# One fixed order of the steps on each engine, in place of repeated turns, in a fused three-stage decoder layer

### What does this kernel compute?

```python
# x, ctx: (16, 256, 256) float32
# A: gated scan attention
z = causal_conv4(x @ in_proj_w); x_val, gate, s = z[:, :, :256], silu(z[:, :, 256:512]), z[:, :, -32:]
p_w = exp(clip(scale * s)) * time_weight
re, im, den = cumsum(p_w * poly * cos(phi)), cumsum(p_w * poly * sin(phi)), cumsum(p_w)   # phi = x_val * theta
y = rmsnorm(re / den, im / den) @ [W_re, W_im]
x = layernorm(x + (y * gate) @ out_proj_w)
# B: auto-correlation attention with ctx
corr = irfft(rfft(x @ Wq + bq) * conj(rfft(ctx @ Wk + bk))).mean(head dims)
w, idx = top_k(corr, 5); v = weighted sum of rolls of (ctx @ Wv + bv) by idx, softmax(w)
x = layernorm(x + v @ Wo + bo)
# C: two branches of 8 experts of rank 64
out_br = ((q V) * cumsum(k W) * softmax(gelu(q r1) r2)) U / n_valid
x = layernorm(x + (out_fwd + alpha * out_inv) @ W_O.T)
```

### What does the change do?

No step is added, removed or altered. `turn` and `chunks` are gone, and every engine's stream is one written-out list of all steps of all eight chunks, with its own interleaving. Instructions, buffers and banks stay, and the interleaving of chunks and sublayers (and of the folds) differs. The cores of the lists:

```diff
-def chunks(t, stages):
-    return [t - n if 0 <= t - n < NCHUNK else None for n in range(stages)]
...
@@ SyncE
-            for i in range(3, NCHUNK - 1):
-                load_x(i + 1)
-                load_residual(i)
-                store(i - 3)
-                load_ctx(i)
-            load_residual(NCHUNK - 1)
-            store(NCHUNK - 4)
-            load_ctx(NCHUNK - 1)
-            store(NCHUNK - 3)
+            load_x(4)
+            load_residual(3)
+            store(0)
+            load_ctx(3)
+            load_x(5)
...
@@ TensorE
-            def turn(a, b, c, d):
...
-                b_corr(c)
-                a_sums(b, 6)
...
-                a_sums(b, 7)
...
-                b_wt(c)
...
-                b_wf(c)
...
-                a_transpose(a, 0)
...
-                a_scores(a)
-                c_own(d, 7)
...
-                b_back(c, 0)
...
-                b_out(c, 1)
-                c_out(d, 0)
-                c_out(d, 1)
...
-                c_transpose(c, 0)
...
-                b_transform(b, "xf", 0)
...
-                c_hidden(c, 0)
...
-                a_sums(a, 0)
...
-                b_spectrum(b, "qa")
...
-                c_running(c, 0)
...
-                a_sums(a, 1)
...
-                b_spectrum(b, "vb")
-                c_own(c, 2)
-                c_running(c, 3)
-                a_sums(a, 5)
...
-            for t in range(NCHUNK + 3):
-                turn(*chunks(t, 4))
+            a_squares(0)
...
+            a_transpose(1, 0)
...
+            a_scores(1)
...
+            b_transform(0, "cf", 0)
...
+            b_spectrum(0, "qa")
...
+            b_spectrum(0, "vb")
+            b_corr(0)
+            a_sums(1, 0)
+            b_wt(0)
+            b_wf(0)
+            a_sums(1, 1)
+            a_sums(1, 2)
+            b_back(0, 0)
...
+            b_out(0, 1)
...
+            a_sums(1, 3)
+            c_transpose(0, 0)
...
+            c_hidden(0, 0)
...
+            a_sums(1, 4)
...
+            a_sums(1, 5)
+            c_logits(0)
+            a_sums(1, 6)
+            c_running(0, 0)
+            a_sums(1, 7)
...
+            a_transpose(2, 0)
...
+            c_weights(0)
...
+            c_spread(0, 0)
+            c_running(0, 1)
...
+            a_sums(2, 0)
...
+            c_own(0, 7)
...
+            c_out(0, 0)
+            c_out(0, 1)
+            a_sums(2, 4)
+            b_back(1, 0)
...
+            c_running(5, 1)
...
+            b_corr(6)
...
+            c_own(5, 5)
...
+            a_sums(7, 0)
...
+            a_sums(7, 1)
...
+            c_own(5, 7)
...
+            c_out(5, 0)
+            c_out(5, 1)
+            a_sums(7, 4)
...
+            a_sums(7, 7)
...
+            c_transpose(6, 0)
...
+            c_hidden(6, 0)
...
+            b_transform(7, "xf", 0)
...
+            b_corr(7)
...
+            c_out(6, 0)
+            b_back(7, 0)
...
+            c_out(6, 1)
+            b_out(7, 0)
+            b_out(7, 1)
+            c_transpose(7, 0)
...
+            c_out(7, 1)
@@ ScalarE
...
+            a_angles(0, 3)
+            fold(0)
+            fold(1)
+            fold(2)
+            fold(3)
+            fold(4)
+            a_squares(0, 1)
+            fold(5)
+            fold(6)
+            fold(7)
+            fold(8)
+            fold(9)
+            fold(10)
+            a_angles(0, 4)
+            a_squares(0, 2)
+            a_angles(0, 5)
+            fold(11)
+            fold(12)
+            a_squares(0, 3)
+            a_angles(0, 6)
...
@@ VectorE
...
+            a_moments(1, 1)
+            a_fraction(1, 3)
+            a_scan(1, 1)
+            b_products(0)
+            b_heads(0)
+            a_moments(1, 2)
+            a_fraction(1, 4)
+            b_topk(0)
+            b_weight(0)
+            a_scan(1, 2)
+            a_accumulate(1, 1)
+            b_apply(0)
+            b_mix(0)
+            a_moments(1, 3)
+            a_fraction(1, 5)
+            a_scan(1, 3)
+            a_accumulate(1, 2)
+            a_moments(1, 4)
...
```

More of the change, by code:

```diff
@@ new lines, in _ @@
+            c_running(1, 2)
+            c_spread(1, 2)
+            c_own(1, 2)
+            c_running(1, 3)
+            c_spread(1, 3)
+            c_own(1, 3)
+            c_running(1, 4)
+            c_spread(1, 4)
+            c_own(1, 4)
+            a_sums(3, 1)
+            c_running(1, 5)
+            c_spread(1, 5)
+            b_corr(2)
+            c_own(1, 5)
+            c_running(1, 6)
+            c_spread(1, 6)
+            a_sums(3, 2)
+            b_wt(2)
+            c_own(1, 6)
@@ new lines, in _ @@
+            b_wf(2)
+            c_running(1, 7)
+            c_spread(1, 7)
+            c_own(1, 7)
+            a_sums(3, 3)
+            a_sums(3, 4)
+            c_out(1, 0)
+            c_out(1, 1)
+            a_sums(3, 5)
+            a_sums(3, 6)
+            a_sums(3, 7)
+            a_squares(3)
+            b_back(2, 0)
+            b_back(2, 1)
+            a_factor(3, 0)
+            a_factor(3, 1)
+            b_out(2, 0)
+            b_out(2, 1)
+            a_out(3, 0)
+            a_transpose(4, 0)
@@ new lines, in _ @@
+            c_spread(2, 2)
+            c_own(2, 2)
+            c_running(2, 3)
+            c_spread(2, 3)
+            b_corr(3)
+            a_sums(4, 0)
+            c_own(2, 3)
+            c_running(2, 4)
+            c_spread(2, 4)
+            b_wt(3)
+            c_own(2, 4)
+            b_wf(3)
+            c_running(2, 5)
+            c_spread(2, 5)
+            a_sums(4, 1)
+            a_sums(4, 2)
+            c_own(2, 5)
+            c_running(2, 6)
+            c_spread(2, 6)
+            b_back(3, 0)
@@ new lines, in _ @@
+            c_own(3, 2)
+            c_running(3, 3)
+            a_sums(5, 0)
+            c_spread(3, 3)
+            c_own(3, 3)
+            c_running(3, 4)
+            b_corr(4)
+            a_sums(5, 1)
+            c_spread(3, 4)
+            c_own(3, 4)
+            c_running(3, 5)
+            c_spread(3, 5)
+            c_own(3, 5)
+            c_running(3, 6)
+            c_spread(3, 6)
+            c_own(3, 6)
+            c_running(3, 7)
+            c_spread(3, 7)
+            c_own(3, 7)
@@ new lines, in _ @@
+            b_wt(4)
+            a_sums(5, 2)
+            a_sums(5, 3)
+            b_wf(4)
+            c_out(3, 0)
+            c_out(3, 1)
+            b_back(4, 0)
+            b_back(4, 1)
+            a_sums(5, 4)
+            b_out(4, 0)
+            a_sums(5, 5)
+            a_sums(5, 6)
+            b_out(4, 1)
+            a_sums(5, 7)
+            a_squares(5)
+            b_transform(5, "cf", 0)
+            b_transform(5, "cf", 1)
+            a_factor(5, 0)
+            c_transpose(4, 0)
@@ new lines, in _ @@
+            c_own(4, 2)
+            c_running(4, 3)
+            a_sums(6, 0)
+            a_sums(6, 1)
+            c_spread(4, 3)
+            c_own(4, 3)
+            c_running(4, 4)
+            c_spread(4, 4)
+            c_own(4, 4)
+            c_running(4, 5)
+            c_spread(4, 5)
+            b_corr(5)
+            c_own(4, 5)
+            c_running(4, 6)
+            c_spread(4, 6)
+            a_sums(6, 2)
+            c_own(4, 6)
+            b_wt(5)
+            c_running(4, 7)
@@ new lines, in _ @@
+            c_spread(4, 7)
+            c_own(4, 7)
+            b_wf(5)
+            a_sums(6, 3)
+            c_out(4, 0)
+            c_out(4, 1)
+            b_back(5, 0)
+            b_back(5, 1)
+            a_sums(6, 4)
+            b_out(5, 0)
+            a_sums(6, 5)
+            a_sums(6, 6)
+            b_out(5, 1)
+            a_sums(6, 7)
+            a_squares(6)
+            b_transform(6, "cf", 0)
+            b_transform(6, "cf", 1)
+            a_factor(6, 0)
+            c_transpose(5, 0)
@@ new lines, in _ @@
+            c_hidden(7, 2)
+            c_hidden(7, 3)
+            c_logits(7)
+            c_running(7, 0)
+            c_own(7, 0)
+            c_turn(7)
+            c_weights(7)
+            c_spread(7, 0)
+            c_running(7, 1)
+            c_spread(7, 1)
+            c_own(7, 1)
+            c_running(7, 2)
+            c_spread(7, 2)
+            c_own(7, 2)
+            c_running(7, 3)
+            c_spread(7, 3)
+            c_own(7, 3)
+            c_running(7, 4)
+            c_spread(7, 4)
@@ L1237, in _ @@
-            for t in range(NCHUNK + 3):
-                turn(*chunks(t, 4))
+            a_transpose(0, 0)
+            a_transpose(0, 1)
+            a_scores(0)
+            a_project(0, 0)
+            a_exp(0)
+            a_linear(0, 0)
+            a_project(0, 1)
+            a_angles(0, 0)
+            a_angles(0, 1)
+            a_linear(0, 1)
+            a_project(0, 2)
+            a_project(0, 3)
+            a_gate(0, 0)
+            a_gate(0, 1)
+            a_angles(0, 2)
+            a_squares(0, 0)
@@ new lines, in _ @@
+            fold(13)
+            fold(14)
+            fold(15)
+            fold(16)
+            fold(17)
```

(455 more changed lines are left out.)

1355 lines of the change are left out of this document (1096 added, 259 removed).

### What did one profiled run look like?

How to read it: one execution, slowest core, us unless ns; L and a number is a source line. 1 busy time by engine, 2 the same in 40 slices (tenths; PEclk the granted TensorE clock), 3 DMA queues, 4 the chain that set the end, 5 groups by cost and what they waited for, 6 DMA issues and landing times. The chain is left out here.

```text
span 1075.7 us, 10422 instructions
## 1 busy us (share of the span) xinstructions
PE 960.7 (89%) x3460; PEld 587.8 (55%) x3482; DVE 852.4 (79%) x1459; ACT 471.9 (44%) x736; POOL 45.9 (4%) x64
## 2 busy tenths in 40 slices
PE   2596685889999999999999999999999998998696
PEld 1253352655467545855485547754675467547245
DVE  3769699999997999799989999799979984173232
ACT  1465364268333943285328633583339411410310
POOL 0001000020001000100000000000010001000000
PEclk9799897899999999999999999999999999999789
DMA  7700010010001000010001000100010000000000
GB/s 211 164 1 0 20 39 1 20 39 1 0 21 41 19 1 21 1 59 0 20 1 59 1 0 21 59 1 1 1 52 8 1 1 20 1 0 1 19 1 20
DMA packets 38167, 25.45 MB, mean 24 GB/s; under 512 B 17991, under 2 KB 37474, under 8 KB 38114
## 3 DMA queue, kind: packets, MB, share of 16 engines
q1 hardware_dynamic: 38114, 24.78, 8.0%
HBM read 20.58 MB, written 4.19 MB: 23 GB/s over the span
## 5 line engine op out<-in xcount | busy, mean ns | idle before, releaser
L1462 DVE TENSOR_TENSOR_SCAN sc<-mask,sc 128x1024 f32<-128x1024 bf16 x64 | 146.2, 2284 | 0.1
L585 PE MATMUL ps<-sc,wy 128*128 128x512 f32 x256 | 126.2, 621 | 13.5 <-DVE sc L1462 10.8
L767 PE MATMUL ps<-x2t,mv 128*128 128x512 f32 x256 | 122.5, 601 | 3.2 <-DVE prod L1707 3.1
L758 PE MATMUL ps<-cum,mw 128*128 128x512 f32 x256 | 123.6, 606 | 1.2 <-ACT wparts L1136 1.2
L786 PE MATMUL ps<-up,prod 128*128 128x256 f32 x512 | 115.9, 379 | 0.9 <-DVE prod L1707 0.9
L786 PEld LDWEIGHTS ps<-up,prod 128*128 128x128 f32 x512 | 94.8, 190 | 13.8 <-issue 1.7
L1145 ACT ACTIVATE cs<-ps 128x512 f32<-128x512 f32 x64 | 37.7, 589 | 113.3 <-PE ps L758 112.5
L1454 DVE TENSOR_TENSOR sc<-sc,g 128x1024 f32<-128x1024 f32 x64 | 77.6, 1212 | 9.7 <-ACT sc L1030 9.5
L585 PEld LDWEIGHTS ps<-sc,wy 128*128 128x128 f32 x256 | 48.0, 195 | 66.0 <-issue 50.2
L758 PEld LDWEIGHTS ps<-cum,mw 128*128 128x128 f32 x256 | 47.5, 192 | 60.1 <-issue 59.7
L1375 DVE SCALAR_TENSOR_TENSOR zc<-ps,cw,zc 128x510 f32<-128x510 f32 (+2 forms) x96 | 71.0, 745 | 11.2 <-ACT zc L971 8.9
(11 more groups left out here) (253 smaller groups left out, 1628.3 us busy)
## 6 DMA issues: line engine op xcount, KB each, us to landing
xa<-in_x_dram SPq DMA_DIRECT2D x8, 512.0 KB, 3.9
xs_a<-in_x_dram SPq DMA_DIRECT2D x8, 512.0 KB, 3.8
cin<-in_ctx_dram SPq DMA_DIRECT2D x8, 512.0 KB, 5.6
out_dram<-prod SPq DMA_DIRECT2D x8, 512.0 KB, 4.8
win<-in_L_attn_in_proj_w_dram SPq DMA_DIRECT2D x1, 512.0 KB, 4.1
prod<-in_L_ffn_V_fwd_dram SPq DMA_DIRECT2D x2, 256.0 KB
prod<-in_L_ffn_W_fwd_dram SPq DMA_DIRECT2D x2, 256.0 KB
prod<-in_L_ffn_W_inv_exp_dram SPq DMA_DIRECT2D x2, 256.0 KB
```

Of the source, the lines that this page charges most:

```text
L585: last = mm(y, wy[:, 1 - c, m, :], sc[:, u % 4, c, :], start=(m == 0 and c == 0), stop=(m == M - 1 and c == 1))
L758: last = mm(o, mw[:, t, br, c:c + P], cum[:, t, :], start=(t == 0), stop=(t == 1))
L767: last = mm(o, mv[:, t, br, c:c + P], x2t[:, t, :], start=(t == 0), stop=(t == 1))
L1462: V.tensor_tensor_scan(flat, mask[:, 0:2 * T], flat, 0.0, ALU.mult, ALU.add)\
```

### How long did it take before?

| what | value |
|---|---|
| time, median of 3 runs | 1076.63 us (1075.76 to 1078.91) |
| profiled execution: its own time | 1077.53 us |
| profiled execution: span | 1075.7 us |
| TensorE matmul (PE) busy | 960.7 us, 89% |
| VectorE (DVE) busy | 852.4 us, 79% |
| ScalarE (ACT) busy | 471.9 us, 44% |
| mean granted TensorE clock | 0.963 of full speed |

### Did it help?

Run time went down by 3.2%.

| | before | after |
|---|---|---|
| median | 1077.2 us | 1042.38 us |
| range | 1075.76 to 1078.91 us | 1041.56 to 1042.53 us |
| span of the profiled execution | 1075.7 us | 1040.5 us |

The ratio is 0.9675, with a 95% interval of 0.9658 to 0.9691: 34.8 us faster. The forecast was 1051.5 us, with a range of 1036 to 1070.

The account below looks back on a forecast made before the run. TensorE was taken to bound the kernel once the pipeline is full. About 20 us from the start, 3 from the full middle and 2 from the drain made 25, so 1076.6 - 25 is about 1051.5 us, range 1036 to 1070.

Parts of the forecast that it names:

- the full stretch: From 225 to 875 us: TensorE busy 635.45 of 650 us, so of the 14.5 us left the change gives 3.
- the 42.3 us that TensorE idled from 75 to 225 us: Start, where VectorE's scans of chunks 0 and 1 starve TensorE: about half the idle time goes, 20 us.
- The folds' term: Start: spreading the folds on ScalarE removes VectorE's wait behind them, put at 9.5 us.
- The term of the moved C work: Start: C steps of chunk 0 moved among A's sums of chunk 1 fill TensorE's idle time, about 11 us.
- the waits on B's correlation: B of chunk 0, brought forward: its correlation still waits for VectorE, 9.2 us.
- the pair of scores: Waits on the pair of scores, 10.8 us, have no cause to go.
- The drain: From 875 us on, 26.3 us idle: the last chain stays; only a 2 us gain was counted.
- the wait of C's transposes on B's norm: In the drain: this wait of 9.5 us may shrink by 2 us.
- The way to a slower kernel: TensorE stands at B's steps, 3 us more in each of eight chunks, fill only 10: about 1090 us; slower 0.08.

### Why was the prediction right, and which of its terms were too small?

The main cause of the 34.8 us: TensorE, which bounds this kernel, was given work of sublayer C of chunk 0 while VectorE's scans of chunk 1 held everything else up, and the order of all later steps kept that lead of C over A to the end. With the head of C of chunk 0 alone moved back out of A of chunk 1, in the new order otherwise whole, the kernel took 1061.5 us instead of 1042.4, 19 us more. With the early C kept but the old order behind it, the kernel took 1066.0 us, no better than with the folds moved alone, so the two parts count only together. The second cause is the place of the weight folds on TensorE and ScalarE (with the bias steps on VectorE): with them alone put back, the new order took 1055.3 us, 13 us more; with them alone moved in the old order, the kernel took 1066.9 us, 10 us less than before.

- That TensorE bounds the full stretch and little is to be won there: right. Of the 650 us from 225 to 875 it was busy 635.5 before and 638.1 after. The prediction put 3 us on this, and 2.7 came.
- That about half of the 42.3 us that TensorE idled from 75 to 225 us would go: right. 22.5 us went.
- The folds' term, put at VectorE's wait of 9.5 us behind ScalarE: right in kind and nearly in size. The run with the folds alone gained 10 us; undoing them in the new order cost 13.
- The term of the moved C work was put at 11 us, and this is the term that was mis-sized: undoing that move cost 19 us, in the trace 13.0 us of idle time and 4.8 of busy time. The idle part was nearly right; what was put at nothing, here and in the whole sum, is the clock. Before, TensorE was granted 0.87 of its full clock from 75 to 225 us, its idle pauses lying between matmuls; after, 0.97. Over the run its busy time fell by 8.5 us with no work removed: eight transposes at the head of A of chunk 1 took 1.94 us before and 1.16 after, and the mean projection matmul fell from 654 to 636 ns. The prediction counted only idle time. With the head of C of chunk 0 moved back the clock in the start was 0.92. (5.1 of the 13.0 us of idle time came where the moved steps stood close together in A of chunk 2, so the 19 us may not be the worth of the early place alone.) The Trainium skill, in "TensorE: Matmul & The Clock Gate", section "What's actually happening", says that the engine runs at either 1.2 or 2.4 GHz, cold or busy; the trace agrees: the granted clock was 0.50 while the eight transposes took 1.94 us, and 1.00 while they took 1.16.
- That the waits on B's correlation (9.2 us) and on the pair of scores (10.8 us) had no cause to go: a miss. They fell to 5.8 and 6.2. It is the new order and not the folds that did it for the correlation: with the folds alone moved this wait stayed at 9.2, and with them alone put back in the new order it stayed at 5.8. On VectorE the products of B of chunk 0 now stand right behind the second scan of chunk 1, where they used to stand behind the seventh; that this place is the reason was not tried alone. Of the waits on the pair, the one of 6.2 us in chunk 0 stayed and the one of 4.6 us in chunk 1 is gone.
- The drain, the part in which no new chunk enters, was given 2 us of idle time. From 875 us on TensorE's idle time fell from 27.0 us to 20.9, and the wait of C's transposes on B's norm from 9.5 to 5.3 us. This term too was small, by 4.
- Against it stands a cost that was not foreseen: the first 75 us idle 4.6 us more, 35.7 instead of 31.1, as the folds that filled them came later. With the folds alone put back they idle 31.9 us, with the folds alone moved 36.2.
- In sum: idle time 115.0 to 88.3, which is 26.7 of the forecast's 25, and 8.5 us of busy time on top. That 26.7 and 25 lie so near is partly luck: the unforeseen 4.6 us nearly cancel what the start (by 2.5) and the drain (by 4) gave beyond their terms.
- The way to a slower kernel, an in-order TensorE standing at B's steps with other work ready behind them, did not come about in the new order but is real. One turn, cut from the new order and repeated from the first chunk on, with the folds near their new places, made TensorE stand 14.1 us at the back transform of B of chunk 0, and took 1076.7 us, no better than before.

What the prediction did not see at all is how much hangs on the order behind the start. It took it that work moved forward leaves the drain of itself. With the new start up to chunk 3 and the old order from there, the kernel took 1066.0 us: the start was as full, but at the head of A of chunk 3 TensorE ran out of work (16.5 of 25 us busy at a clock of 0.80, where the new order has 24.1 at 1.00), C fell back to its old lag, and the stretch from A of the last chunk to the end took 316.9 us, as of old, where the new order takes 279.2. With the new start up to chunk 2 and one short-lag turn repeated behind it, the kernel took 1070.3 us, 28 more than with the new order. About half of that came at the seam: the turn has the head of C where the new start had already done it, so TensorE was busy 13.0 of the first 22.2 us of A of chunk 2, at a clock of 0.81, where the new order has 21.6 of 24.1 at 1.00, and A of chunk 3 started 16.0 us later. The last part, from A of the last chunk to the end, took 9.9 us more. The four chunks between took only 3.5 us more together, though most of VectorE's waits for ScalarE in the convolution and score steps, 29 us where the new order has 7, fall there. That this turn is the best of its kind is not shown; whether turns could keep the gain stays open.

The new order interleaves stretches bound by VectorE with work for TensorE. The Trainium skill, "Perfetto Trace Analysis", section "Optimization Strategy", says that interleaving regimes in which different engines are the most contended may improve the time. The runs agree: TensorE's busy time from 75 to 225 us grew from 107.7 us to 130.3.

### What carries over to other kernels?

In a pipeline of chunks whose bounding engine is busy all through the middle, look at how far the last stage runs behind the first: work of the late stage done early, in the starved start, shortens the drain, if the order behind it keeps the lead. Work that is moved forward leaves a hole at its old place, and both mixed orders here lost time at that hole, and more in the drain. So a new start must be judged together with the steady order. One-time work (here the folds) is better spread than put in a block ahead of a step that the first chunk waits for; in this kernel that was worth 10 to 13 us. When idle time of TensorE is counted, look also at the granted clock of its matmuls between the pauses: here 8.5 us of busy time went along with 26.7 us of idle time.

### What did the runs show of the hardware?

The same eight transposes at the head of A of chunk 1 ran at either level of TensorE's clock. Before, and then after:

```profile
112.70:114.60 1.90, 1.90 (x9) 1.82 (x10) 1.37 (x2) 0.60 (x1) 0.00 (x0) 0.50 0.00 0
101.90:103.10 1.20, 1.16 (x8) 0.84 (x8) 1.17 (x2) 0.50 (x1) 0.00 (x0) 1.00 0.00 0
```

At a granted clock of 0.50 (1.2 GHz) they took 1.94 us, at 1.00 (2.4 GHz) 1.16 us. Ahead of the first, from 108.0 to 112.7 us, TensorE had been busy 1.58 of 4.70 us; ahead of the second, from 98.0 to 101.9 us, 3.18 of 3.90.

The mean clock of a whole span does not give this cost, as it also counts the time in which TensorE idles. (1 - clock) x span was 39.8 us before and 26.0 after, 13.8 us apart, while the busy time of the same matmuls differed by 8.5 us. For the new start with the repeated turn it was 37.4 us, 11.4 above the kernel after, and its busy time, 963.8 us, was 11.6 above, so the two can also come out alike. These traces lack about the same number of records.
